# Head stacks by quadrant matmuls, with later queries and values projected in the loop

**Profiler page.** One profiled execution on the slowest core, in us unless ns is written; L12 is line 12 of the kernel. 1 busy time (PEld: TensorE's weight loads), 2 busy tenths in 40 slices (PEclk: granted clock), 3 DMA queues, 4 the chain that ended last, 5 costly groups with the idle time before them and its releaser, 6 DMA issues.

```text
span 147.5 us, 6505 instructions; the slowest of 8 cores (145.0 to 147.5 us)
## 1 busy us (share of the span) xinstructions
PE 127.8 (87%) x2967; PEld 109.9 (74%) x2967; DVE 120.8 (82%) x202; ACT 94.5 (64%) x127; POOL 21.9 (15%) x39
## 2 busy tenths in 40 slices
PE   0099977855999999997999999999999998997873
PEld 0079742543888989985998998999998886996563
DVE  5594769989867999999729999999999999942831
ACT  3039562892697799988916949949798557840040
POOL 8452174500000000000000000120000061000220
PEclk9999999999999999999779999999999999999999
DMA  5794098893640360045000000000000000000001
GB/s 106 158 249 125 2 263 212 238 279 81 119 99 4 76 136 12 4 99 114 9 4 4 4 4 0 4 7 4 4 18 4 4 4 4 10 17 0 4 0 36
DMA packets 17146, 9.32 MB, mean 63 GB/s; under 512 B 10840, under 2 KB 16608, under 8 KB 16992
## 3 DMA queue, kind: packets, MB, share of 16 engines
q1 hardware_dynamic: 17120, 8.92, 24.9%
HBM read 6.29 MB, written 2.64 MB: 61 GB/s over the span
## 4 chain that ended last, share of the span: by engine, by line
PE 67%; DVE 19%; issue 6%; ACT 3%; DMA 2%; POOL 1%; DVEq 0%; ACTq 0%; POOLq 0%
PE ps_s L424 12%; PE ps_s L417 9%; PE ps_x L466 6%; PE ps_x L487 6%; PE ps_x L446 5%; PE ps_x L438 4%; DVE k L956 4%; PE ps_s L552 3%; DVE q L956 3%; PE ps_s L429 3%; PE ps_x L561 2%; PE ps_s L466 2%; DMA weights<-x 2%; PE ps_x L539 2%; ACT weights L737 2%
## 5 line engine op out<-in xcount | busy, mean ns | idle before, releaser
L1012 DVE TENSOR_TENSOR weights<-weights,mb 128x2048 f32<-128x2048 f32 (+1 forms) x17 | 36.9, 2172 | 0.0
L737 ACT COPY weights<-ps_s 128x1024 f32<-128x1024 f32 x32 | 31.8, 1020 | 5.9 <-PE ps_s L424 5.1
L745 ACT ACTIVATE weights<-weights 128x2048 f32<-128x2048 f32 (+1 forms) x17 | 30.7, 1815 | 2.5 <-DVE weights L1012 2.3
L424 PE MATMUL ps_s<-qq,tr 128*128 128x32 bf16 x640 | 26.4, 194 | 1.0 <-issue 1.0
L417 PE MATMUL ps_s<-qh,k 128*128 128x64 bf16 x512 | 25.5, 193 | 0.4 <-ACT weights L737 0.4
L417 PEld LDWEIGHTS ps_s<-qh,k 128*128 128x128 bf16 x512 | 20.8, 98 | 3.6 <-ACT weights L737 1.2
L424 PEld LDWEIGHTS ps_s<-qq,tr 128*128 128x128 bf16 x640 | 22.4, 100 | 1.1 <-issue 1.1
L987 DVE TENSOR_TENSOR mtmp<-weights 128x1024 f32<-128x1024 f32 x15 | 18.3, 1218 | 2.2 <-ACT weights L737 2.1
L1266 POOL TENSOR_TENSOR rstd<-var,minus_half 128x1 f32<-128x1 f32 x4 | 2.2, 557 | 101.4 <-DVE var L1036 101.4
L751 ACT COPY mb<-ps_x 128x512 f32<-128x512 f32 x16 | 9.4, 590 | 11.0 <-PE ps_x L446 10.9
L1002 DVE TENSOR_REDUCE top<-ps_x 128x4 f32<-128x512 f32 x16 | 10.9, 682 | 4.0 <-PE ps_x L438 3.7
(11 more groups left out here) (135 smaller groups left out, 195.3 us busy)
## 6 DMA issues: line engine op xcount, KB each, us to landing
stack_q<-weights SPq DMA_DIRECT2D x6, 288.0 KB, 3.8
tv<-relv_ext SPq DMA_DIRECT2D x1, 1536.0 KB, 8.7
qq<-stack_q SPq DMA_DIRECT2D x6, 256.0 KB, 5.1
qh<-stack_q SPq DMA_DIRECT2D x6, 128.0 KB, 4.4
stack_q<-weights SPq DMA_DIRECT2D x3, 192.0 KB, 4.7
w_sb<-w SPq DMA_DIRECT2D x2, 256.0 KB, 4.5
weights<-stk SPq DMA_DIRECT2D x1, 512.0 KB, 7.0
cst_sb<-cst SPq DMA_DIRECT2D x1, 352.0 KB, 3.5
```

The source lines that it names most:

```text
L424: mm = pe.matmul(cols[:, :, q:q + 2], tr[:, j0:j0 + P], qq[:, g % 2, :, UQ * j + q:UQ * j + q + 2], start=False, stop=(q == UQ - 2), skip_ ...
L737: act.copy(dst, src).then_inc(evacuated, 1)
L745: act.activation(v, v, ACT.Exp, scale=SCALE).then_inc(exped, 1)
L1012: dve.tensor_tensor(v, v, m, ALU.subtract).then_inc(shifted, 1)
```

**Old kernel.**

| quantity | before |
|---|---|
| time, median of 3 runs | 149.32 us (147.62 to 149.81) |
| profiled execution: its time / span of its slowest core | 149.33 us / 147.5 us |
| spans of the 8 cores | 145.0 to 147.5 us |
| TensorE matmul busy | 127.8 us (87%) |
| VectorE busy | 120.8 us (82%) |
| ScalarE busy | 94.5 us (64%) |
| GpSimd busy | 21.9 us (15%) |
| chain that ended last, by engine | TensorE 67%, VectorE 19%, issue 6%, ScalarE 3%, DMA 2% |

**Computes.**

```python
x = x + 0.5 * ffn(layernorm(x))                       # ffn: relu(x @ W1 + b1) @ W2 + b2
# attention on layernorm(x):
q, k, v = heads(x @ Wq.T + bq), heads(x @ Wk.T + bk), heads(x @ Wv.T + bv)
idx = clip(r[None, :] - r[:, None], -128, 128) + 128
scores = (q @ k.T + einsum('bhqd,qkd->bhqk', q, rel_k[idx])) / sqrt(8)
w = softmax(scores)
out = w @ v + einsum('bhqk,qkd->bhqd', w, rel_v[idx])
x = x + out @ Wo.T + bo
x = x + 0.5 * ffn(layernorm(x))
```

**Modification.** The 36 copies into `q3` and `k3` are gone. TensorE reads the parts where they lie, 32 rows at a time: for each part, each quadrant `b` of 32 rows goes through a 32x128 matrix into its own PSUM bank, and the three parts add up in PSUM (48 matmuls of 128 columns for queries, 24 of 256 columns for each half of the keys). The stack matrices come as bfloat16. Casts are cut anew: two halves of 64 queries and two halves of the keys, each shared by ScalarE and VectorE. Queries 256 to 511 are projected in the loop after the first unit's scores, and so are the values, whose biases TensorE adds with a row of ones. The value layouts are read from PSUM. The queries go to HBM in two pieces (128 and 256 queries). Warming matmuls between the stacks fall from 21 to 3.

```diff
-            def spread_part(hf, n, i):
...
-                for dst, rows, some in spread_rows(hf, n):
-                    dve.tensor_copy(dst[32 * i:32 * i + 32], parts[rows, i, some]).then_inc(spread_of[hf], 1)
...
+            def stack_queries(i):
+                pe.wait_ge(q_part[i], 1)
+                for beta in range(4):
+                    for b in range(4):
+                        mm = pe.matmul(ps_x[:, 512 * b + P * beta:512 * b + P * beta + P],
+                                       stk_bf[32 * b:32 * b + 32, SEL_R + PARTS * beta + i, :], qp[32 * b:32 * b + 32, i, 0:P],
+                                       start=(i == 0 and beta == 0), stop=(i == PARTS - 1 and beta == 3), skip_group_check=True)
+                if i == PARTS - 1:
+                    mm.then_inc(q_stacked, 1)
+            def stack_keys(hf):
+                for i in range(PARTS):
+                    pe.wait_ge(k_part[i], hf + 1)
+                    for al in range(2):
+                        for b in range(4):
+                            mm = pe.matmul((ps_s, ps_x)[hf][:, 512 * b + HALF_S * al:512 * b + HALF_S * (al + 1)],
+                                           stk_bf[32 * b:32 * b + 32, SEL_K + PARTS * al + i, :],
+                                           kp[32 * b:32 * b + 32, i, HALF_S * hf:HALF_S * (hf + 1)],
+                                           start=(i == 0 and al == 0), stop=(i == PARTS - 1 and al == 1), skip_group_check=True)
+                mm.then_inc(k_stacked, 1)
+            def project_later_queries():
+                pe.matmul(ps_r[:, 0:HALF_S], wq_sb[:], xnT[1][:, HALF_S:S], start=True, stop=True).then_inc(later_q_done, 1)
+            def project_values():
...
+                for n in range(2):
+                    bank = ps_x[:, 512 * (2 + n):512 * (3 + n)]
+                    for c in range(NC):
+                        cols = bank[:, P * c:P * c + P]
+                        pe.matmul(cols, xnT[1][:, P * c:P * c + P], wv_sb[:], start=True, stop=False)
+                        mm = pe.matmul(cols, ones_row[:], bv_sb[0:1, :], start=False, stop=(n == 0))
+                        if n == 1:
+                            ends = relv_far[0:1, c // 2, :].unsqueeze(1).to_broadcast([1, H, HD])
+                            mm = pe.matmul(cols.rearrange("p (h d) -> p h d", d=HD), ones_row[:], ends, start=False, stop=True)
+                    mm.then_inc(v_done, 1)
...
+            for i in range(PARTS):
+                stack_queries(i)
+            pe.wait_ge(q_left, 1)
             pe.wait_ge(k_left, 2)
...
+            warm(WARM_SPLIT, ps_s[:, 0:S])
+            stack_keys(0)
...
             scores(0, (0, 1))
...
+            stack_keys(1)
...
             scores(0, (2, 3))
+            project_later_queries()
+            project_values()
             scores(1, (0, 1))
...
+            left_queries()
+            left_keys(0)
+            lower_queries()
+            lower_keys(0)
+            left_keys(1)
+            query_casts(QUERY_HALVES[0])
+            key_cast(0)
+            lower_keys(1)
+            query_casts(QUERY_HALVES[1])
+            key_cast(1)
...
             pair_max(0)
             unit_max(0)
             pair_max(1)
+            dve.wait_ge(seats_set, 1)
+            dve.wait_ge(v_done, 1)
+            lay_values(dve.tensor_copy, 0)
```

More of the change, by code:

```diff
@@ L59 @@
 W_BUFS = 3
-WARM_NORM, WARM_SPLIT, WARM_STACK, WARM_VALUES, WARM_END = (7, 3), 10, 8, 3, 4
+WARM_NORM, WARM_SPLIT, WARM_END = (7, 3), 3, 4
 def seat(h):
@@ L105, in stack_constants @@
     p, r = np.arange(P)[:, None], np.arange(P)[None, :]
-    i, head, hp, pair = p // 32, (p % 32) // HD, r // HALF, np.array(PAIRS)[r % NP]
+    head, hp, pair = p % 32 // HD, r // HALF, np.array(PAIRS)[r % NP]
     same_d = p % HD == (r % HALF) // NP
-    mats = [same_d & (head == 2 * al + hp) & (pair[:, :, operand] == i) for operand in (1, 0) for al in range(2)]
-    mats += [same_d & (head == beta) & (pair[:, :, 0] == i) for beta in range(4)]
-    return np.ascontiguousarray(np.concatenate(mats, axis=1).astype(np.float32))
+    mats = [same_d & (head == 2 * al + hp) & (pair[:, :, 1] == i) for al in range(2) for i in range(PARTS)]
+    mats += [same_d & (head == beta) & (pair[:, :, 0] == i) for beta in range(4) for i in range(PARTS)]
+    one = np.where(np.concatenate(mats, axis=1), 0x3F80, 0).astype(np.uint16)
+    return np.ascontiguousarray(one).view(np.float32)
 CW = small_constants().shape[1]
@@ L150, in build @@
         sel = cst_sb[:, C_SEL:CW].rearrange("p (a b c) -> p a b c", a=2, b=3)
-        stk_bf = sb("stk_bf", [P, SEL_N, P], BF16)
+        ones_row = sb("ones_row", [1, P])
+        xn2T = sb("xn2T", [P, S])
         zeros = sb("zeros", [P, S], BF16)
@@ L190, in build @@
         xn4 = [w[0][:, 0, NC * i:NC * i + NC, :] for i in range(2)]
-        xnT = [w[0][:, 1 + i, 0:NC, :].rearrange("p m t -> p (m t)") for i in range(2)]
+        xnT = [w[0][:, 1, 0:NC, :].rearrange("p m t -> p (m t)"), xn2T[:]]
         hT = w[0][:, 3].rearrange("p (i m) t -> p i (m t)", m=NC)
@@ L197, in room @@
             return [flat[:, int(a):int(z)] for a, z in zip(at, at[1:])]
-        x_in, xb, relk_f, relk_rest, relk_mix, relk_part, kp, k_rest, q_rest = room(
-            1, [S, S, NEARW, NEARW, NEARW, NEARW, PARTS * S // 2, S, S])
+        x_in, xb, relk_f, relk_rest, relk_mix, relk_part, kp, k_rest = room(
+            1, [S, S, NEARW, NEARW, NEARW, NEARW, PARTS * S // 2, S])
         x_in, xb = (t.rearrange("p (c d) -> p c d", c=NC) for t in (x_in, xb))
         relk_part = relk_part.bitcast(BF16)[:, 0:NEARW]
-        stk_f, qp, qe, qo, v_raw, v_sum = room(2, [SEL_N * P] + 3 * [PARTS * S // 2] + 2 * [S])
-        v_raw, v_sum = (t.rearrange("p (c d) -> p c d", c=NC) for t in (v_raw, v_sum))
+        stk_f, qp, qe, qo, q_rest = room(2, [SEL_N * P // 2] + 3 * [PARTS * S // 2] + [S])
+        stk_bf = stk_f.bitcast(BF16).rearrange("p (n r) -> p n r", n=SEL_N)
         kp, qp, qe, qo = (t.bitcast(BF16).rearrange("p (i s) -> p i s", i=PARTS) for t in (kp, qp, qe, qo))
@@ L240, in build @@
         half_made, xb_made, x1_made, x1_biased = sem("half_made"), sem("xb_made"), sem("x1_made"), sem("x1_biased")
-        stk_cast = sem("stk_cast")
-        k_done, q_done, v_done = sem("k_done"), sem("q_done"), sem("v_done")
+        q_done, k_done, later_q_done, v_done = sem("q_done"), sem("k_done"), sem("later_q_done"), sem("v_done")
         k_part, q_part = [[sem(f"{n}_part{i}") for i in range(PARTS)] for n in "kq"]
[L244 to L249, removed]
+        k_left, q_left, later_q, later_q_left = sem("k_left"), sem("q_left"), sem("later_q"), sem("later_q_left")
+        q_low, even_odd = sem("q_low"), [sem("even_odd1"), sem("even_odd2")]
+        tr_step, ones_made = sem("tr_step"), sem("ones_made")
+        q_stacked, k_stacked = sem("q_stacked"), sem("k_stacked")
+        q_cast_act, q_cast_dve, k_cast_act, k_cast_dve = sem("q_cast_act"), sem("q_cast_dve"), sem("k_cast_act"), sem("k_cast_dve")
         v_laid = [sem("v_pad_laid"), sem("v_far_laid")]
@@ L294, in build @@
         CHUNK_HALVES = [((0, 1), (2, 3))] * (NC - 1) + [((2, 3), (0, 1))]
[L298 to L333, removed]
+        LATER = [slice(P, 2 * P), slice(2 * P, S)]
+        N_STORED = 16 * 3 * PARTS
+        def cast_queries(copy, share, of_heads, q):
+            rows = slice(HALF * share, HALF * share + HALF)
+            src = ps_x[rows].rearrange("r (h q) -> r h q", h=H)[:, :, q]
+            if of_heads:
+                return copy(qh[rows, 0, :, q].rearrange("r (a hp) q -> r hp a q", hp=2)[:, share],
+                            src.rearrange("r (a hp) q -> r hp a q", hp=2)[:, share])
+            return copy(qq[rows, 0, :, q].rearrange("r h (q two) -> r two h q", two=2)[:, share],
+                        src.rearrange("r h (q two) -> r two h q", two=2)[:, share])
@@ new lines, in build, with cast_keys, load_queries @@
+        QUERY_HALVES = [slice(0, HALF), slice(HALF, P)]
+        def cast_keys(copy, share, hf):
+            bank = (ps_s, ps_x)[hf][:, 1024 * share:1024 * share + 1024]
+            return copy(k2[:, 4 * share:4 * share + 4, HALF_S * hf:HALF_S * (hf + 1)],
+                        bank.rearrange("p (a s) -> p a s", a=4))
+        def load_queries(sp, g):
+            q = slice(P * g, P * g + P)
+            for hp in range(2):
+                rows = slice(HALF * hp, HALF * hp + HALF)
+                sp.dma_start(qh[rows, g % 2].rearrange("r (a hp) q -> r hp a q", hp=2)[:, hp],
+                             stack_q[0].rearrange("(a hp) d c s -> hp (d c) a s", hp=2)[hp][:, :, q]
+                             ).then_inc(q_ready[g], 16)
+                sp.dma_start(qq[rows, g % 2], stack_q[1 + hp].rearrange("h d c s -> (d c) h s")[:, :, q]
+                             ).then_inc(q_ready[g], 16)
@@ L355, in _ @@
             sp.dma_start(tv[:], bass.AP(relv_ext.tensor, 0, [[HD, P], [1, TVW * HD]])).then_inc(tv_loaded, 16)
[L358 to L375, removed]
```

(236 more changed lines are left out.)

17 lines of the change are left out of this document (9 added, 8 removed).

**Forecast.** The prediction took VectorE's chain of copies, splits and casts to bound the start, then TensorE the loop. Unit two starting 5.6 us earlier, less about 1 us given back, left 4.6 us: 144.7 us, range 142.0 to 148.5.

**Outcome.** The edit cost 6.2% of the run time.

The kernel became slower: 157.98 us median of 4 runs (157.38 to 158.28), against 148.63 us for the kernel before, measured beside it. The ratio is 1.062, with a 95% interval of 1.0499 to 1.0741.

The account below looks back on a forecast made before the run.

Parts of the forecast that it names:

- 20 float32 matmuls at 0.13 us each, 2.65 us: Value projections on TensorE ahead of the second unit's scores, claimed to add 2.65 us before it starts.
- The sum's 0.35 us for the later queries: Later queries' projection ahead of the second unit, claimed to take 0.35 us.
- The copies had been the path: Before the second unit's scores: VectorE's copies, splits and casts make an 18.97 us chain; 20 copies alone are 7.40 us.
- the rival put forward: Stacks: row quadrants do not overlap, a key stack takes 3.6 us, kernel about 152.4 us; slower by over 2% had 0.13.
- the first unit's scores end at 30.6 us: After VectorE's shortened chain of splits, casts and second key stack, the other half of these scores comes at 30.6 us.
- 33.6 forecast: Second unit's start, after later queries and values: near 33.6 us instead of 39.24, 5.6 us earlier.
- the sum's 3.0: Values and later queries ahead of the second unit: 2.65 us for 20 float32 matmuls and 0.35 us for queries.
- the loop, which was to give back about 1 us: Loop loses about 1 us: VectorE lays values ahead of a maximum TensorE awaits, and ScalarE splits later queries.

**Why the prediction was wrong.**

**The main cause.** The kernel became 9.4 us slower because the values' 20 float32 projections, biases included, stand on TensorE between the first and the second unit of the loop, and took 12.98 us on the slowest core, where the four projections of the kernel before took 1.06 us while TensorE was waiting anyway. With four projections at the same place and the biases added on VectorE the kernel took 144.99 us, 2.6% faster than before.

**The step that failed** is one term of the sum that led to the forecast: "20 float32 matmuls at 0.13 us each, 2.65 us". It was mis-sized in three ways, each with its number.

- The record count was misread. "x8" in the row of the kernel before is four projections of two records each, so one is 0.27 us there, not 0.13. Twenty of them with no change of rows measured 4.47 us at 2.4 GHz, 0.22 each. That page-reading error alone is 1.8 us. (The sum's 0.35 us for the later queries was 0.43 at this clock.)
- A change between 128 rows and one row keeps the weight load of a projection from running ahead of it. That raised 0.22 to 0.41 us at 2.4 GHz; 15 of the 20 follow such a change, so 15 times 0.19, or 2.9 us. With the same 20 projections ordered by rows, a core that kept full clock took 4.65 us for them; on the slowest core, order and clock together, they took 5.80 us instead of 12.98, and the kernel took 151.94 us. The Trainium skill, "TensorEngine Tiling (Array Packing)", under Key Properties, says that switching the tiling mode, not just the tile, drains TensorE. It does not say that one row and 128 rows are different modes; if they are, the 0.19 us agree with it.
- The rest, 12.98 - 4.47 - 2.9 = 5.6 us, is the clock: on the slowest core it stood at 1.2 GHz from about 29 to 53 us, through all the projections.

**The clock** stands in no term of the prediction. It fell at two places. On five of the eight cores of the changed kernel it fell before the values, between 27.9 and 31.4 us, in a stretch in which TensorE waits for VectorE's casts and has fewer warming matmuls than before. Six warming matmuls more in one of these waits let every core begin the values at full clock and brought the kernel from 157.98 to 154.84 us. That the missing warming matmuls caused this fall is not shown: the kernel before, which has 21 between the stacks where the changed one has 3, has a fall of about 3 us at this stage on five cores.

And it fell amid the one-row matmuls: on five cores of the changed kernel (at 36.9 us on one), on all eight with the six warming matmuls more, and on seven of eight with the projections ordered by rows. With the biases taken over 128 rows, same count and order, it fell on no core during the values, and the kernel took 150.39 us. Around all of these falls the trace shows TensorE busy throughout, with matmul ends that are modelled; with the projections ordered by rows, the one-row ones followed each other every 0.22 us, as those over 128 rows did. The Trainium skill, "TensorE: Matmul & The Clock Gate", Part 1, ties the clock to how busy TensorE has been of late and warns of idle gaps. The early fall, amid waits, is of that kind; the fall at 36.9 us, with the busy column at 1.00, does not follow from it, and there the measurement decides. Why one-row matmuls let the clock fall stays open.

**What was right, and what was luck.** The copies had been the path: without them the first scores began 9.5 us earlier. Matmuls over quadrants of 32 rows do run side by side, so the rival put forward, which had them in series at 3.6 us a key stack and the kernel at 152.4 us, was the wrong one: a key stack of 24 matmuls took 0.86 us at full clock and 1.43 on the slowest core, mostly at half.

The kernel with the biases on VectorE took 144.99 us, near the 144.7 forecast, but two errors cancel in that. The prediction let the first unit's scores end at 30.6 us; in that run they ended at 32.76 on a core that kept its clock and at 33.69 on the slowest. There the first key cast waited for three warming matmuls and the first key stack on TensorE (24.06 to 25.66 us), which the sum leaves out; how the rest divides was not tried. That the second unit began at 34.08 us on the one core and at 35.87 on the slowest, against 33.6 forecast, owes to queries and values that took 1.3 and 2.2 us there instead of the sum's 3.0. And the loop, which was to give back about 1 us, was 1 us shorter: from the second unit to the end it took 107.3 us, against 108.3 before and 107.9 after the change.

**What stays open.** Between the biases over 128 rows (150.39 us) and those on VectorE (144.99) lie 5.4 us. In the profiled executions the spans differ by 4.8 us: the second unit began 2.6 us later (38.44 against 35.87), where the projections are 4.47 against 1.33 us, and from there to the end the slowest cores took 109.6 and 107.3 us; why was not tried. Nor was the early fall of the clock taken out of the kernel at 144.99 us. An estimate of its price from the core spans of that kernel's four runs is 1.7 us: a mean of 140.7 us for cores at full clock, 142.4 for those with the fall.

**What to carry to other kernels.**

When work is moved onto an engine to free another, size it by count of operations and not of records, at the place where it will stand: nothing hid TensorE's 13 us between two units, while VectorE, which waits there for ScalarE's evacuations, does the same additions off the path. A bias from a single row of ones is no cheap extra: here it cost as much as a projection over 128 rows (0.22 us), 0.19 us more at each change of rows, and the clock besides. If it must be on TensorE, order the matmuls by number of rows, or take the bias over all 128; the kernel then took 151.94 and 150.39 us instead of 157.98, though neither beat the kernel before.

**What the runs showed of the hardware that was not expected.**

- TensorE's granted clock fell from full to 0.50 while it ran matmuls over one row and the trace, whose matmul ends are modelled, showed it busy without a gap (36.9 us on one core, 39 us on another where these matmuls were ordered together). With the same matmuls over 128 rows it did not fall on any of eight cores.
- Alternating between 128 rows and one row cost 0.19 us a float32 projection of 128 columns at 2.4 GHz (0.41 against 0.22) and 0.29 at 1.2 GHz (0.72 against 0.43).
- Matmuls of 32 rows in four quadrants, each into its own PSUM bank, ran side by side: 24 of 256 columns in 0.86 us, 36 ns each, where 8 over 96 rows had taken 1.05 to 1.19 us, 131 to 149 ns each.
